# Row-half logits, a dense stage that also sums the adjacency, and one program for closing and spreading, in a one-core graph network on Trainium2

## The chip, the cores and the metric

The kernel runs on one core of one Trainium2 chip. Its engines work from instruction streams of their own and meet at semaphores: TensorE (PE, with its weight loads PEld), VectorE (DVE), ScalarE (ACT), GpSimd (POOL), and SyncE (SP), which here only issues transfers (DMAs) between device memory and the on-chip memory. The metric is device microseconds (us) of one execution.

## The reference, cut to what matters

N = 2048 nodes, D = 512 features, adj a 2048 x 2048 matrix of zeros and ones. Four residual layers follow each other, each on h = relu(layernorm(x)):

```
x += GAT(h, adj)                      # 8 heads, then a four-layer dense network
x += diffusion(h, adj)                # two steps; gamma and beta scale its layernorm
x += adj @ (Dinv (adj + adj.T + 2I)/2 Dinv) @ h
x += adj @ (h @ weight) + bias

# diffusion, for each of two steps
logits = (Xa@W1) @ W2 @ (Xa@W3).T     # 2048 x 2048, contracts over 64
A = softmax of the logits kept by top-p 0.9, row by row
Xf = R @ Xf;  Xa = A @ Xa;  Z += Xf @ U1[s] + Xa @ U2[s]
Y = X + Z;  result = layernorm(Y) * gamma + beta
```

## The kernel before

Rows are worked in 16 tiles of 128. `project` and `attend` make the first layer's heads; the change leaves them alone. Each stage is a block in which every engine has its own program in a written order; a block ends when all engines have come to its end.

`dense` (L597) runs the four-layer network in four chunks `c` of 512 columns. PE makes layers 1 to 3 (L674, L680, L684), each waiting for ACT's copy of the one before, then layer 4 of four tiles into banks 3 to 6 (L691). DVE waits until POOL has added `b4` to all 16 tiles of x (L636, `dve.wait_ge(biased, NT)`), then adds bank to x (L663) and takes row statistics (L665). PE's layer 4 of a chunk waits for the four L663 of the chunk before, since the banks are the same. SP stores x1 in four pieces of 1 MB (L627).

`queries` makes keys and queries of the diffusion; `keys` holds 2048 columns on 64 partitions, and DVE's loop is a `walk` with a hardware loop.

`diffuse_first` (L928) and `diffuse_second` (L1260) run the two steps in turns `p`, written by `turns`: p = -1, 0, 1 in line, p = 2 to 13 as six rounds of a hardware loop with two turns each, the rest in line. PE's turn p works on the product of tile p-1 (transposes L1180/L1570, `multiply` L1188/L1578), makes the logits of tile p+2 (L1165/L1555), spreads tile p (L1206/L1615) and sends a vote (L1256/L1630) to DVE. The logits are four matmuls into four banks, one row group of 64 partitions:

```
for k in range(4):
    last = pe.matmul(ps_logits[:, k * BANK:(k + 1) * BANK], q_ring[0:64, lane, :],
                     keys[:, k * BANK:(k + 1) * BANK], start=True, stop=True)
last.then_inc(logits, 1)
```

DVE's turn finds the top-p cut of tile p (`refine`): in the first step `pick` (L1038) finds candidates of tile p+2 from the logits, in the second a `MAX8` search, `decide_cut` (L1384 to L1389, with ACT's sums L1501 and L1507) and `row_max` (L1365). The vote leads to `dve.If` (L1079/L1445) around a fallback that is seldom taken; behind it `cut_done` lets PE and ACT start the next turn. L1395 and L1398 are among the first instructions of a turn of DVE in the second step; L1076 and L1442 read the vote.

`close_diffusion` (L1634) loads y and x1 whole, measures y (L191), makes the constants of all 16 tiles at once (`norm_constants`, a block of its own), then ACT centres (L1674), POOL adds `beta` to x1 (L1681), DVE multiplies by gamma (L1688), adds (L1693) and measures (L1697); SP stores x2; `norm_constants` again; then `normed_halves`: ACT writes the normalised tile as f32 and f16 (L1736, L1737), DVE the rest as f16 (L1745). All 16 tiles pass one block before any enters the next.

`spread_propagate_convolve` (L1749) starts after it. For the eight first tiles of output, in eight banks, PE adds twice the own rows (L1799) and then, tile by tile of `j`, 16 matmuls with `mean[:, j]` (L1809), where `mean` = adj + adj.T, made by DVE just ahead (L1942) from adj, loaded tile by tile. The other eight output tiles follow (L1822), then propagation (L1837, with a per-tile layernorm L1964 to L1971 and L1924/L1926 on POOL) and the last layer (L1881).

Of the kernel before, what the change touches and what calls it, by code (L numbers as in the profile page):

```python
# [143 lines left out]
def queries_of(q_rows, t):  # L144

    return q_rows[bass.ts(t, P), :][0:64, 0:P]

# [449 lines left out]
def dense(nc, m, x, b1, b2, b3, w4, b4, x1_rows):  # L597
# [7 lines left out]
    b1_sb, b2_sb, b3_sb, b4_sb = m.f32(116, 2), m.f32(116.125, 1), m.f32(116.25, 2), m.f32(117, D)  # L605
    with ExitStack() as ctx:
# [6 lines left out]
        stats_done, stored = sem("stats_done"), sem("stored")  # L613
        block = ctx.enter_context(nc.Block())

        @block.sync
        def _(sp):
            with nc.allow_non_contiguous_dma(reason="bias columns"):
                sp.dma_start(b1_sb, columns(b1)).then_inc(b_in, 16)
                sp.dma_start(b2_sb, columns(b2)).then_inc(b_in, 16)  # L620
                sp.dma_start(b3_sb, columns(b3)).then_inc(b_in, 16)
            sp.dma_start(b4_sb, on_all(b4)).then_inc(b_in, 16)
            sp.dma_start(w4_sb, w4.rearrange("(k p) n -> p k n", p=P)).then_inc(w_in, 16)
            sp.dma_start(x_sb, rows(x)).then_inc(x_in, 16)
            def turn(c):
                sp.wait_ge(x1_done, c * 4 + 4)
                sp.dma_start(rows(x1_rows)[:, bass.ts(c, 4), :], x_sb[:, bass.ts(c, 4), :]).then_inc(stored, 16)  # L627
            repeat(sp, 4, turn)
            sp.wait_ge(stored, 64)

        @block.gpsimd
        def _(pool):
# [4 lines left out]
            repeat(pool, NT, turn)  # L637

# [18 lines left out]
        @block.vector  # L657
        def _(dve):
            dve.wait_ge(biased, NT)
            def turn(c):  # L660
                for i in range(4):
                    dve.wait_ge(l4_done, c * 4 + i + 1)
                    dve.tensor_tensor(x_sb[:, c * 4 + i, :], x_sb[:, c * 4 + i, :], m.bank(3 + i), ALU.add).then_inc(x1_done, 1)  # L663
                    dve.wait_ge(x1_done, c * 4 + i + 1)
                    dve.bn_stats(m.stats[:, c * 4 + i, :], x_sb[:, c * 4 + i, :]).then_inc(stats_done, 1)  # L665
            repeat(dve, 4, turn)
# [54 lines left out]
def queries(nc, m, t_w1, t_w2, t_w3, q_rows):  # L721
# [3 lines left out]
    keys, query = m.f32(128, N, parts=64), m.f32(136, N, parts=64)  # L725
    h_t, w1_t, w2_sb, ring = m.f32(144, 2, KT, P), m.f32(156, D, parts=64), m.f32(148, 64, parts=64), m.f32(150, 2, D)
    step = m.norm
    with ExitStack() as ctx:
# [40 lines left out]
        def _(dve):  # L769
# [13 lines left out]
            def keep(t):  # L783
                dve.wait_ge(qk_done, t + 1)
                dve.tensor_scalar(query[:, bass.ts(t, P)], ps_qk[0:64, 0:P], 0.0, None, ALU.add).then_inc(qk_kept, 1)
                dve.tensor_scalar(keys[:, bass.ts(t, P)], ps_qk[64:P, 0:P], 0.0, None, ALU.add).then_inc(qk_kept, 1)
            walk(dve, tile, 2)
# [140 lines left out]
def diffuse_first(nc, m, u_keep, u_next, q_in, q_out, v_rows, xf_rows, y_out):  # L928
# [4 lines left out]
    keys, next_keys = m.f32(128, N)[0:64, :], m.f32(128, N)[64:P, :]  # L933
# [11 lines left out]
    q_stage = q_ring[64:P, 0, :]  # L945
# [15 lines left out]
    with ExitStack() as ctx:  # L961
# [21 lines left out]
        def _(sp):  # L983
            def turn(p, lane, group):
                if isinstance(p, int) and p == -1:
                    for t in range(2):
                        sp.dma_start(q_ring[0:64, t, :], queries_of(q_in, t)).then_inc(q_landed[t], 16)
# [3 lines left out]
                if exists(p, 2) and exists(p, 0):  # L991
                    sp.wait_ge(logits, p + 1)
                    sp.dma_start(q_ring[0:64, lane, :], queries_of(q_in, p + 2)).then_inc(q_landed[lane], 16)
# [37 lines left out]
        def _(dve):  # L1031
            links = []

            def pick(t, lane):
                dve.wait_ge(logits, t + 1)
# [70 lines left out]
        def _(act):  # L1106
# [7 lines left out]
            def turn(p, lane, group):  # L1114
# [37 lines left out]
                if exists(p, -1):  # L1152
                    act.wait_ge(qk_done, p)
                    act.activation(next_keys[:, tile_rows(p - 1)], ps_t[1][64:P, 0:P], ACT.Copy).then_inc(qk_kept, 1)
                    wait(act, q_stored, (p - 1) * 16)
                    act.activation(q_stage, ps_t[1][0:64, 0:P], ACT.Copy).then_inc(qk_kept, 1)
            turns(act, turn, NT + 1)

        @block.tensor
        def _(pe):  # L1160
            def make_logits(t, lane, loads):
                pe.wait_ge(q_landed[lane], loads * 16)
# [97 lines left out]
def diffuse_second(nc, m, u_first, u_second, q_in, v_rows, xf_rows, y_in, y_out):  # L1260
# [3 lines left out]
    keys = m.f32(128, N)[64:P, :]  # L1264
# [34 lines left out]
    with ExitStack() as ctx:  # L1299
# [20 lines left out]
        def _(sp):  # L1320
            def turn(p, lane, group):
                if isinstance(p, int) and p == -1:
                    for t in range(2):
                        sp.dma_start(q_ring[64:P, t, :], queries_of(q_in, t)).then_inc(q_landed[t], 16)
# [5 lines left out]
                if exists(p, 2) and exists(p, 0):  # L1330
                    sp.wait_ge(logits, p + 1)
                    sp.dma_start(q_ring[64:P, lane, :], queries_of(q_in, p + 2)).then_inc(q_landed[lane], 16)
# [27 lines left out]
        def _(dve):  # L1360
            links = []

            def row_max(t, lane):
                dve.wait_ge(logits, t + 1)
# [113 lines left out]
            turns(dve, turn, NT)  # L1478
# [71 lines left out]
        def _(pe):  # L1550
            def make_logits(t, lane, loads):
                pe.wait_ge(q_landed[lane], loads * 16)
                wait(pe, exp_done, t)
                for k in range(4):
                    last = pe.matmul(ps_logits[:, k * BANK:(k + 1) * BANK], q_ring[64:P, lane, :],  # L1555
                                     keys[:, k * BANK:(k + 1) * BANK], start=True, stop=True)
                last.then_inc(logits, 1)
# [76 lines left out]
def close_diffusion(nc, m, y_rows, x1_rows, x2_rows, gamma, beta, adj, adj_landed):  # L1634

    y, x = m.f32(64, NT, D), m.f32(96, NT, D)
    gamma_sb, beta_sb = m.f32(192, D), m.f32(194, D)
    step = m.norm
    with ExitStack() as ctx:
        def sem(name):  # L1640
            return ctx.enter_context(nc.semaphore("F_" + name))

        y_in, x_in, g_in, stats_done = [sem(f"y_in{c}") for c in range(4)], sem("x_in"), sem("g_in"), sem("stats_done")
        block = ctx.enter_context(nc.Block())

        @block.sync
        def _(sp):
            for c in range(4):
                sp.dma_start(y[:, 4 * c:4 * c + 4, :], rows(y_rows)[:, 4 * c:4 * c + 4, :]).then_inc(y_in[c], 16)
            sp.dma_start(x, rows(x1_rows)).then_inc(x_in, 16)  # L1650
            sp.dma_start(gamma_sb, on_all(gamma)).then_inc(g_in, 16)
            sp.dma_start(beta_sb, on_all(beta)).then_inc(g_in, 16)
            for t in range(4):
                sp.dma_start(m.f32(160, 4, N)[:, t, :], adj[tile_rows(t), :]).then_inc(adj_landed[t], 16)
            sp.wait_ge(x_in, 16)
            sp.wait_ge(g_in, 32)

        @block.vector
        def _(dve):
            measure_chunks(dve, y, y_in, m.stats, stats_done)  # L1660
    norm_constants(nc, m, "F1")
    with ExitStack() as ctx:
        def sem(name):
            return ctx.enter_context(nc.semaphore("G_" + name))

        centred, scaled, shifted, x_done, stats_done, x_stored = (sem("centred"), sem("scaled"), sem("shifted"), sem("x_done"),
                                                                  sem("stats_done"), sem("x_stored"))
        block = ctx.enter_context(nc.Block())

        @block.scalar  # L1670
        def _(act):
            act.activation(m.scratch[:, 0:1], m.minus_half[:, :], ACT.Identity)
            def turn(t):
                act.activation(y[:, t, :], y[:, t, :], ACT.Identity, scale=column(step[:, 4, :], t),  # L1674
# [381 lines left out]
```

## Time and profile before

| what | value |
|---|---|
| median of 3 timed runs | 2547.86 us (2547.61 to 2548.58) |
| profiled execution, its own time | 2549.74 us |
| span of the profiled execution | 2547.9 us, granted clock 0.92 of full |
| PE busy | 2093.3 us (82%) |
| DVE busy | 1512.6 us (59%) |
| ACT busy | 1074.8 us (42%) |
| POOL busy | 279.8 us (11%) |
| transfers | 117.83 MB, mean 46 GB/s |

The profiled execution's time is its span and about 1.8 us around it. The busy shares are means over stages with different limits, so the stages have to be read one by one. By the first and last instructions of each, the stages lie at: dense 588.6 to 687, queries 687 to 739, first step 739 to 1304, second step 1304 to 2032, closing 2032 to 2139, the first eight output tiles of the spreading 2139 to 2200, the rest to the end at 2547.9.

### The profile page before, as it was taken

Reading aid. Unit: us, or ns where it says so; the run is one execution under the profiler, and the core shown is the slowest. Engines: PE = TensorE matmul, PEld = TensorE weight load, DVE = VectorE, ACT = ScalarE, POOL = GpSimd, SP = SyncE. Lnnn points to the kernel's source line nnn. Section 1 sums busy time; section 2 is a strip of 40 time slices with the busy share of each in tenths; the row PEclk is TensorE's granted clock in tenths of the full one; section 3 lists DMA queues with packets and bytes.
Section 4 is the critical chain, followed back from the end, with each engine's and each line's share of the span. In section 5 each row is a group of like instructions: output and inputs, shape, how many; then the busy total and the mean of one; then the engine's idle time right before and its main releaser. Section 6 shows DMA issues by size and latency. Waiting matters only on the chain. (4 is left out here: it accounts for less than half of the span.)

```text
span 2547.9 us, 31252 instructions
## 1 busy us (share of the span) xinstructions
PE 2093.3 (82%) x9099; PEld 928.3 (36%) x9099; DVE 1512.6 (59%) x4253; ACT 1074.8 (42%) x1263; POOL 279.8 (11%) x399
## 2 busy tenths in 40 slices
PE   3969999997668999999956787877878704999999
PEld 2532222222343444444423333333333301444444
DVE  4138999982256666666517878787878576212210
ACT  2437777761132222222337666666767113211100
POOL 0001111113010111111100000000000040000030
PEclk9979999998878999999977999998989956999999
DMA  5420001002110000000050000000000164120001
GB/s 206 149 80 1 34 1 33 1 0 95 54 43 15 28 23 27 26 23 27 31 188 1 19 10 18 9 18 10 14 14 17 37 231 163 52 87 0 0 25 41
DMA packets 51009, 117.83 MB, mean 46 GB/s; under 512 B 4856, under 2 KB 9848, under 8 KB 46776
## 3 DMA queue, kind: packets, MB, share of 16 engines
q1 hardware_dynamic: 50592, 115.97, 12.6%
q10 hardware_dynamic: 288, 0.52, 0.1%
q14 instruction: 95, 0.78, 0.1%
q8 instruction: 34, 0.56, 0.1%
HBM read 86.00 MB, written 30.47 MB: 46 GB/s over the span
## 5 line engine op out<-in xcount | busy, mean ns | idle before, releaser
L526 DVE SCALAR_TENSOR_TENSOR arena<-arena,scratch 128x1024 f32<-128x1024 f32 x256 | 312.8, 1285 | 38.1 <-ACT arena L503 38.1
L503 ACT ACTIVATE arena<-arena,scratch 128x1024 f32<-128x1024 f32 x256 | 273.5, 1140 | 93.9 <-PE banks L575 83.9
L569 PE MATMUL banks<-arena,scratch 128*64 128x512 f32 x1024 | 240.4, 609 | 33.2 <-DVE arena L526 26.4
L1578 PE MATMUL banks<-arena 128*128 128x512 f16 x768 | 178.7, 386 | 16.8 <-DVE arena L1372 16.6
L1501 ACT ACTIVATE scratch<-arena 128x2048 int8<-128x2048 f32 x80 | 160.2, 2002 | 74.5 <-DVE arena L1389 72.1
L1188 PE MATMUL banks<-arena 128*128 128x512 f16 x768 | 175.3, 382 | 13.2 <-DVE arena L1049 13.2
L1507 ACT ACTIVATE scratch<-arena 128x2048 int8<-128x2048 f32 x80 | 160.1, 2002 | 2.1
L569 PEld LDWEIGHTS banks<-arena,scratch 128*64 128x64 f32 x1024 | 68.8, 138 | 201.5 <-issue 140.8
L1615 PE MATMUL banks<-arena 128*128 128x512 f16 x512 | 118.4, 391 | 16.5 <-ACT arena L1527 16.5
L575 PE MATMUL banks<-arena,ones 128*32 128x512 f32 x1024 | 123.1, 598 | 0.0
L1206 PE MATMUL banks<-arena 128*128 128x512 f16 x512 | 118.2, 385 | 1.6 <-ACT arena L1141 1.6
L1188 PEld LDWEIGHTS banks<-arena 128*128 128x128 f16 x768 | 74.4, 98 | 114.4 <-DVE arena L1049 19.6
L1578 PEld LDWEIGHTS banks<-arena 128*128 128x128 f16 x768 | 74.9, 99 | 111.2 <-DVE arena L1372 26.1
L1837 PE MATMUL banks<-arena 128*128 128x512 f16 x512 | 113.0, 379 | 0.0
L1881 PE MATMUL banks<-arena 128*128 128x512 f16 x512 | 110.7, 379 | 0.0
L1570 PE MATMUL banks<-eye,arena 128*128 128x128 f32 x256 | 49.8, 345 | 66.6 <-DVEq L1451 66.6
L1799 PE MATMUL banks<-arena 128*128 128x512 f16 (+1 forms) x32 | 10.6, 463 | 112.4 <-DVE arena L1938 112.4
L1049 DVE SCALAR_TENSOR_TENSOR arena<-banks,arena 128x512 f16<-128x512 f32 x64 | 42.8, 689 | 90.4 <-ACT arena L1112 90.4
L491 POOL COPY scratch<-arena 128x256 f32 (+1 forms) x64 | 60.4, 944 | 324.1 <-PE banks L575 324.1
L1555 PE MATMUL banks<-arena 64*128 64x512 f32 x128 | 69.6, 691 | 31.6 <-ACT arena L1512 24.5
L1165 PE MATMUL banks<-arena 64*128 64x512 f32 x128 | 69.6, 691 | 22.8 <-ACT arena L1118 14.2
L1038 DVE MAX8 arena<-banks 128x8 f32<-128x64 f32 x512 | 68.7, 225 | 26.4 <-issue 26.4
(309 smaller groups left out, 3419.9 us busy)
## 6 DMA issues: line engine op xcount, KB each, us to landing
arena<-in_adj_t SPq DMA_DIRECT2D x16, 1024.0 KB, 4.8
arena<-in_adj SPq DMA_DIRECT2D x16, 1024.0 KB, 7.5
arena<-u_rows SPq DMA_DIRECT2D x4, 2048.0 KB, 9.5
x_rows<-arena SPq DMA_DIRECT2D x8, 1024.0 KB, 4.3
y_rows<-arena SPq DMA_DIRECT2D x32, 256.0 KB, 2.0
arena<-in_x SPq DMA_DIRECT2D x4, 1024.0 KB, 14.1
arena<-in_x SPq DMA_DIRECT2D x1, 4096.0 KB, 15.8
arena<-in_u SPq DMA_DIRECT2D x4, 1024.0 KB, 11.9
```

Source lines behind the costliest of these rows:

```text
L503: act.activation(weights[:, slot * 4 + q, :], u_all[r % 2][:, q, :], ACT.Exp, bias=bias).then_inc(exp_done, 1)
L526: dve.scalar_tensor_tensor(w, w, d_at(m.dst_floor, t, quad * 4 + q), m.adj_t[:, t, half * HALF:(half + 1) * HALF], ALU.max, ALU.mult).then ...
L569: pe.matmul(ps_sum[pair][64 * q:64 * q + 64, c * BANK:(c + 1) * BANK], own[:, slot, (2 * pair + q) * HD:(2 * pair + q + 1) * HD], weights[ ...
L575: last = pe.matmul(ps_den[32 * q:32 * q + 32, c * BANK:(c + 1) * BANK], m.ones[:, :], weights[:, slot * 4 + q, c * BANK:(c + 1) * BANK], s ...
L1188: last = pe.matmul(ps_x, at[:, g % 2, a, j * P:(j + 1) * P], xf[:, 4 * g + j, b, :], start=first and a == b, stop=final and a == 1)
L1206: pe.matmul(ps_x, m.adj_t[:, j, tile_rows(p)], xf[:, j, k, :], start=j == 0 and k == 0, stop=False)
L1501: act.activation(junk, e_of[nxt], ACT.Sign, bias=of(nxt, NEG_C), accum_out=of(nxt, SIGNS)).then_inc(signed, 1)
L1507: act.activation(junk, e_of[nxt], ACT.Relu, bias=of(nxt, NEG_C), accum_out=of(nxt, RELUS)).then_inc(passed, 1)
L1578: last = pe.matmul(ps_x, at[:, g % 2, a, j * P:(j + 1) * P], v[:, 4 * g + j, b, :], start=first and a == b, stop=final and a == 1)
L1615: pe.matmul(ps_x, m.adj_t[:, j, tile_rows(p)], xf[:, j, k, :], start=j == 0 and k == 0, stop=False)
L1837: last = pe.matmul(m.bank(2 + lane), m.adj_t[:, j, bass.ts(t, P)], spread[:, j, k, :], start=j == 0 and k == 0, stop=j == NT - 1 and k == 1)
L1881: last = pe.matmul(m.bank(lane), m.adj_t[:, j, bass.ts(t, P)], halves[:, j, k, :], start=j == 0 and k == 0, stop=j == NT - 1 and k == 1)
```

## The change

- **Logits in row halves.** Keys of columns 0 to 1023 lie on partitions 0 to 63, those of 1024 to 2047 on 64 to 127; the queries are loaded twice, once on either half. The four matmuls of a tile alternate between the halves, each into its own bank, and each raises `logits`, so that waiters wait for four.
- **ACT's loop in the first step** is written as two loops of two rounds with p = 8, 9 in line between them, since the place of the next keys changes at p = 9.
- **DVE's loops** in `queries` and in the second step are written out in line.
- **The adjacency sum** moves to `dense`: adj is loaded there tile by tile (3 slots), DVE adds, SP stores `mean_rows` as f16; `beta` is added there too, by POOL into a ring from which x1 is stored tile by tile.
- **Closing** is gone as blocks. The spreading block loads y, x1 and mean tile by tile (4 slots) and normalises tile by tile on DVE, ACT and POOL; PE takes each tile `j` as its source is ready. POOL multiplies by gamma.

```diff
 # diffuse_first, diffuse_second: logits, queries
-                for k in range(4):
-                    last = pe.matmul(ps_logits[:, k * BANK:(k + 1) * BANK], q_ring[0:64, lane, :],
-                                     keys[:, k * BANK:(k + 1) * BANK], start=True, stop=True)
-                last.then_inc(logits, 1)
+                for c in range(2):
+                    for half in range(2):
+                        last = pe.matmul(ps_logits[:, (2 * half + c) * BANK:(2 * half + c + 1) * BANK],
+                                         q_ring[64 * half:64 * half + 64, lane, :],
+                                         keys[64 * half:64 * half + 64, c * BANK:(c + 1) * BANK], start=True, stop=True)
+                        last.then_inc(logits, 1)
...
-                    sp.dma_start(q_ring[0:64, lane, :], queries_of(q_in, p + 2)).then_inc(q_landed[lane], 16)
+                    for part in (0, 64):
+                        sp.dma_start(q_ring[part:part + 64, lane, :], queries_of(q_in, p + 2)).then_inc(q_landed[lane], 16)
 # diffuse_second, DVE
-            turns(dve, turn, NT)
+            for p in range(-1, NT + 1):
+                turn(p, p % 2, p // 2)
 # dense, SP
+            for t in range(3):
+                load(t)
             sp.dma_start(x_sb, rows(x)).then_inc(x_in, 16)
...
+            for c in range(4):
+                for t in range(4 * c, 4 * c + 4):
+                    sp.wait_ge(added, t + 1)
+                    sp.dma_start(mean_rows[tile_rows(t), :], mean[:, t % 2, :]).then_inc(mean_stored[t % 2], 16)
+                    if t + 3 < NT:
+                        load(t + 3)
+                for t in range(4 * c, 4 * c + 4):
+                    sp.wait_ge(shifted, t + 1)
+                    sp.dma_start(x1_rows[tile_rows(t), :], x1[:, t % 4, :]).then_inc(stored[t % 4], 16)
 # dense, POOL: after the 16 additions of b4
+                pool.tensor_tensor(x1[:, lane, :], x_sb[:, t, :], beta_sb, ALU.add).then_inc(shifted, 1)
 # dense, DVE
-            dve.wait_ge(biased, NT)
...
+            for c in range(4):
+                for t in range(4 * c, 4 * c + 4):
+                    dve.wait_ge(adj_landed[t % 3], 16 * (t // 3 + 1))
+                    wait(dve, mean_stored[t % 2], 16 * (t // 2))
+                    dve.tensor_tensor(mean[:, t % 2, :], adj_in[:, t % 3, :], m.adj_t[:, t, :], ALU.add).then_inc(added, 1)
+                for t in range(4 * c, 4 * c + 4):
+                    dve.wait_ge(l4_done, t + 1)
+                    dve.wait_ge(biased, t + 1)
...
 # close_spread_propagate_convolve: SP, PE, ACT, POOL, DVE
+            for t in range(NT):
+                if t >= 4:
+                    keep_rows(t - 4)
+                sp.dma_start(y[:, t % 4, :], y_rows[tile_rows(t), :]).then_inc(rows_in[t % 4], 16)
+                sp.dma_start(x1[:, t % 4, :], x1_rows[tile_rows(t), :]).then_inc(rows_in[t % 4], 16)
...
+                sp.dma_start(mean[:, t, :], mean_rows[tile_rows(t), :]).then_inc(mean_in[t % 4], 16)
...
+            for j in range(NT):
+                pe.wait_ge(source_low, j + 1)
+                pe.wait_ge(mean_in[j % 4], 16 * (j // 4 + 1))
...
+            for s in range(NT + 3):
+                if s >= 3:
+                    rectify_source(s - 3)
+                if s < NT:
+                    centre(s)
...
+            for s in range(NT + 2):
+                if s < NT:
+                    root_y(s)
+                if 1 <= s < NT + 1:
+                    scale(s - 1)
+                if s >= 2:
+                    root_x2(s - 2)
...
+            for s in range(NT + 4):
+                if s < NT:
+                    measure_y(s)
+                if 3 <= s < NT + 3:
+                    shift_x2(s - 3)
+                if s >= 4:
+                    source_lower(s - 4)
+                if 2 <= s < NT + 2:
+                    add_residual(s - 2)
+                    measure_x2(s - 2)
+                if s < NT:
+                    shift_y(s)
```

`keep_rows` stores x2 of a tile once it is done; `measure_*` is a `bn_stats` and a `bn_aggr`; `root_*` is POOL's power of the variance (for x2 also a product with the degree's root); `shift_*` is one small DVE instruction; `centre` is ACT's first pass, `scale` POOL's product with gamma, `add_residual` DVE's sum with x1, `rectify_source` two passes of ACT (f32 and f16), `source_lower` DVE's f16 rest.

## Rows read from the trace of the kernel before

**Rows 1.** Windows by stage: time, each engine's busy time, granted clock, DMA share, rate.
```profile
core 0: us, PE busy (x) PEld busy (x) DVE busy (x) ACT busy (x) POOL busy (x), PEclk, DMA share, GB/s
588.60:687.00 98.40, 76.52 (x160) 31.00 (x160) 21.81 (x32) 13.97 (x21) 19.59 (x16) 0.93 0.26 93
739.00:1304.00 565.00, 525.06 (x2176) 252.15 (x2176) 324.52 (x1367) 152.71 (x257) 69.05 (x112) 0.96 0.08 29
1304.00:2032.00 728.00, 562.03 (x2176) 263.81 (x2176) 548.58 (x2143) 465.24 (x497) 46.56 (x112) 0.89 0.08 27
2032.00:2139.00 107.00, 0.00 (x0) 0.00 (x0) 65.12 (x97) 34.46 (x51) 32.18 (x18) 0.50 0.43 162
2139.00:2200.20 61.20, 60.99 (x273) 27.23 (x274) 37.04 (x20) 2.79 (x6) 0.00 (x0) 0.96 0.51 206
```

**Rows 2.** Costliest groups by line, from the page: busy us, mean ns, idle before.
```profile
L569 PE MATMUL banks<-arena,scratch 128*64 128x512 f32 x1024 | 240.4, 609 | 33.2 <-DVE arena L526 26.4
...
L1165 PE MATMUL banks<-arena 64*128 64x512 f32 x128 | 69.6, 691 | 22.8 <-ACT arena L1118 14.2
```

**Rows 3.** Timeline of PE, logits of one tile: start, length, instruction, idle before.
```profile
741.14 7.19 PE L1165 MATMUL banks<-arena 64*128 64x512 f32 x8 [8.64 <-DMA arena<-q_rows]
...
1001.15 3.70 PE L1165 MATMUL banks<-arena 64*128 64x512 f32 x8
```

**Rows 4.** Timeline of DVE, reading the vote at p = 12, 13, 14.
```profile
1177.14 0.14 DVE L1076 TENSOR_SCALAR arena<-banks 1x1 int32<-1x1 f32 x1 [4.16 <-PE banks L1256]
...
1209.94 0.14 DVE L1076 TENSOR_SCALAR arena<-banks 1x1 int32<-1x1 f32 x1 [4.15 <-PE banks L1256]
...
1239.72 0.14 DVE L1076 TENSOR_SCALAR arena<-banks 1x1 int32<-1x1 f32 x1 [7.67 <-PE banks L1256]
```

**Rows 5.** Waits of the second step: total us, times, longest.
```profile
PE banks L1570 <- DVEq L1451: 66.6, 16, 4.5
...
DVE arena L1395 <- issue: 23.6, 5, 4.9
...
DVE arena L1365 <- PE banks L1555: 10.0, 2, 7.9
...
DVE arena L1398 <- issue: 9.0, 5, 2.0
```

**Rows 6.** Timeline of DVE, first instruction of turns p = 2, 3 and 14.
```profile
1419.73 0.21 DVE L1395 TENSOR_SCALAR arena<-arena 128x1 f32<-128x1 f32 x1 [1.20 <-DVEq L1449]
...
1461.17 0.21 DVE L1395 TENSOR_SCALAR arena<-arena 128x1 f32<-128x1 f32 x1 [1.41 <-DVEq L1449]
...
1939.21 0.21 DVE L1395 TENSOR_SCALAR arena<-arena 128x1 f32<-128x1 f32 x1 [1.56 <-DVEq L1449]
```

**Rows 7.** One tile's normalisation in the timeline of DVE.
```profile
2266.69 0.69 DVE L1966 BATCH_NORM_STATS2 stats<-arena 128x6 f32<-128x512 f32 x1
2267.42 0.18 DVE L1968 BATCH_NORM_AGGREGATE arena<-stats 128x2 f32<-128x6 f32 x1
2268.61 0.16 DVE L1971 SCALAR_TENSOR_TENSOR norm<-arena,norm 128x1 f32<-128x1 f32 x1 [1.01 <-POOL norm L1926]
```

**Rows 8.** Groups by line within 2064 to 2089.5, where POOL adds beta.
```profile
L1681 POOL TENSOR_TENSOR arena<-arena 128x512 f32 (+1 forms) x16 | 26.3, 1682 | 0.7 <-POOLq L699 0.7
L1693 DVE TENSOR_TENSOR arena<-arena (+1 forms) x7 | 12.2, 1747 | 0.0
```

**Rows 9.** Group by line: the adjacency sum.
```profile
L1942 DVE TENSOR_TENSOR arena<-arena 128x2048 f16<-128x2048 f32 (+1 forms) x16 | 36.1, 2290 | 2.5 <-DMA arena<-in_adj 2.2 <-issue 0.2
```

**Rows 10.** Timeline of the dense stage: POOL's 16 additions, two chunks' layer 4.
```profile
607.24 19.59 POOL L636 TENSOR_TENSOR arena<-arena 128x512 f32<-128x512 f32 x16 [50.13 <-DMA arena<-in_x]
...
653.73 7.13 PE L691 MATMUL banks<-arena 128*128 128x512 f32 x16 [0.92 <-ACT arena L654]
...
674.16 7.13 PE L691 MATMUL banks<-arena 128*128 128x512 f32 x16 [0.92 <-ACT arena L654]
```

**Rows 11.** DMA issues on the page: count, KB each, us to landing.
```profile
arena<-in_x SPq DMA_DIRECT2D x1, 4096.0 KB, 15.8
```

More of the change, by code:

```diff
@@ L146, in queries_of, with keys_of @@
     return q_rows[bass.ts(t, P), :][0:64, 0:P]
+def keys_of(keys, t):
+    part = 64 * (t // (NT // 2))
+    return keys[part:part + 64, (t % (NT // 2)) * P:(t % (NT // 2) + 1) * P]
 def column(table, t):
@@ L594, in _, with dense @@
                 walk_round(pe, r, body, None, close, signal_end)
-def dense(nc, m, x, b1, b2, b3, w4, b4, x1_rows):
+def dense(nc, m, x, b1, b2, b3, w4, b4, beta, adj, x1_rows, mean_rows):
     x_sb = m.f32(64, NT, D)
@@ L623, in _, with load @@
             sp.dma_start(w4_sb, w4.rearrange("(k p) n -> p k n", p=P)).then_inc(w_in, 16)
-            sp.dma_start(x_sb, rows(x)).then_inc(x_in, 16)
[L625 to L629, printed above, removed]
+            sp.dma_start(beta_sb, on_all(beta)).then_inc(beta_in, 16)
+            def load(t):
+                sp.dma_start(adj_in[:, t % 3, :], adj[tile_rows(t), :]).then_inc(adj_landed[t % 3], 16)
+            for t in range(3):
+                load(t)
+            sp.dma_start(x_sb, rows(x)).then_inc(x_in, 16)
+            for c in range(4):
[7 more added lines that the diff above has]
+                    sp.dma_start(x1_rows[tile_rows(t), :], x1[:, t % 4, :]).then_inc(stored[t % 4], 16)
+            for lane in range(4):
+                sp.wait_ge(stored[lane], NT // 4 * 16)
+            for lane in range(2):
+                sp.wait_ge(mean_stored[lane], NT // 2 * 16)
         @block.gpsimd
@@ L1034, in pick @@
             def pick(t, lane):
[L1035 removed]
+                dve.wait_ge(logits, t * 4 + 4)
                 dve.memset(held, 0.0)
@@ L1551, in make_logits @@
             def make_logits(t, lane, loads):
-                pe.wait_ge(q_landed[lane], loads * 16)
+                pe.wait_ge(q_landed[lane], loads * 32)
                 wait(pe, exp_done, t)
[L1554 to L1557, printed above, removed]
+                for c in range(2):
+                    for half in range(2):
+                        last = pe.matmul(ps_logits[:, (2 * half + c) * BANK:(2 * half + c + 1) * BANK],
+                                         q_ring[64 * half:64 * half + 64, lane, :],
+                                         keys[64 * half:64 * half + 64, c * BANK:(c + 1) * BANK], start=True, stop=True)
+                        last.then_inc(logits, 1)
             def turn(p, lane, group):
@@ L2018, in program @@
         attend(nc, m, u_rows, g_w1, g_w2, g_w3)
-        dense(nc, m, x, g_b1, g_b2, g_b3, g_w4, g_b4, x1_rows)
+        dense(nc, m, x, g_b1, g_b2, g_b3, g_w4, g_b4, beta, adj, x1_rows, mean_rows)
         norm_constants(nc, m, "D0")
@@ L2024, in program @@
         diffuse_second(nc, m, u1_0, u1_1, q1_rows, v_rows, xf_rows, y1_rows, y2_rows)
-        adj_landed = [ctx.enter_context(nc.semaphore(f"adj_ahead{k}")) for k in range(4)]
-        close_diffusion(nc, m, y2_rows, x1_rows, x2_rows, gamma, beta, adj, adj_landed)
-        spread_propagate_convolve(nc, m, adj, adj_landed, x2_rows, c_w, c_b, out)
+        close_spread_propagate_convolve(nc, m, mean_rows, y2_rows, x1_rows, x2_rows, gamma, c_w, c_b, out)
 def kernel(x, adj, L0_gnn_W, L0_gnn_a1, L0_gnn_a2, L0_gnn_W1, L0_gnn_b1, L0_gnn_W2, L0_gnn_b2, L0_gnn_W3, L0_gnn_b3,
```

290 lines of the change are left out of this document (145 added, 145 removed).

## The prediction

> **What bounds the kernel now.** I read the windows by stage first [rows 1], then in each stage the groups and waits of the engine that is busiest there. There are four cases. In the first step PE is busy for 525 of 565 us. In the second step DVE has 549 of 728 us and PE 562, so the waits have to say who holds whom: PE waits 66.6 us for DVE's `cut_done` in 16 turns [rows 5], 4.2 us each, so DVE sets the turn. In the closing, PE does nothing for 107 us while the 16 tiles pass from block to block; then PE is full for 61.2 us [rows 1]. In the dense stage a chunk takes 674.16 - 653.73 = 20.4 us on PE's chain, and DVE is busy for only 21.8 of 98.4 us [rows 1, 10].
>
> **Closing and spreading: minus 87.** Today both together take 107.0 + 61.2 = 168.2 us [rows 1]. Afterwards a tile's passes are staggered over five steps of DVE and PE follows. One step of DVE in the middle holds two row measures, each 0.73 us from statistics to aggregate and about 0.2 for the aggregate [rows 7], two passes over 512 columns, 0.7 each with what lies around them (like the statistics' 0.69), and two small ones of 0.2: 1.9 + 1.4 + 0.4 = 3.7 us. POOL's step: its two powers, 1.01 us each as DVE waits for them [rows 7], and the product with gamma, 1.68 us by the addition of beta beside a working DVE [rows 8]: 3.7. PE's: 61.2 / 16 = 3.8 [rows 1]. Transfers: y, x1, x2 and mean are 1.31 MB, and 206 GB/s at a share of 0.51 [rows 1] means some 404 GB/s when full: 3.2 us. Four resources end almost together, so the step is longer than the longest. DVE's two-input passes also suffer beside POOL, 1.75 us for L1693 where the same pass alone takes 0.7 [rows 8]; POOL runs a wide product for a third of the step, so I add 0.6 to DVE and take 4.3 us. The total: 3 us until the first rows land, four filling steps of 3.1 (12.5), twelve full steps (51.6), four draining steps of 2.6 (10.5), and PE's last 16 matmuls (3.4): 81 us, 168 - 81 = 87 less. At 3.8 a step, PE's own pace, it is 93 less; with both wide DVE passes at 1.75, so 3.7 + 2.1 = 5.8 a step, 69 less. The sum with adj is no gain here: DVE made it in 36.1 us [rows 9] beside PE's 61.
>
> **Logits, first step: minus 31.** A tile's four matmuls take 3.70 us at full clock, of which 3.42 till the next can start, and 7.19 at half clock at the stage's start [rows 3]. On two row groups, with alternating order, two could run at once. No row here shows row groups side by side. Column groups do: 512 matmuls of L569 (two records each) on two column groups have 240.4 us, 0.47 each, while the 64 of L1165 have 69.6, 1.09 each [rows 2]; that factor is 2.3, part of it clock. I take two at once, 1.71 us less a turn; the ends are 0 and 1.71. PE is the bound there: turn p = 14, which makes no logits, is 29.78 us against 32.80 for p = 13 [rows 4], so nearly all of the 3.42 comes back, and DVE's slack at the vote, 4.15 us, outlasts the 1.71. Thirteen turns give 22 us. At the start logits of tiles 0, 1 and 2 follow each other at half clock with the pick and the exponential between: 3 x 3.4 = 10, less 0.5 for the second query transfer and 0.5 where DVE's pick ends last: 9. The added increments, the second small transfer per turn on SP and ACT's longer code lie beside PE's 31 us turn: nothing; were ACT late by one reload of code as DVE is in the second step [rows 5], 5 us.
>
> By the Trainium skill, page "TensorE: Matmul & The Clock Gate", part 3 on packing, four row tiles of 32 gave a measured 3.07 times, not 4. As an estimate from that page's 77 per cent, a pair would save 1.2 us instead of 1.71 a turn and the whole would come out about 7 us later; the full overlap of column groups in this trace speaks for the larger value.
>
> **Second step: minus 25.** At five returns of DVE's hardware loop L1395 waits 23.6 / 5 = 4.7 us and L1398 another 9.0 / 5 = 1.8 [rows 5]; in turns already in line the first is 1.2 to 1.6 and the second absent [rows 6]. So 5 x (4.7 - 1.4 + 1.8) = 25 us of stalls go. The check by turns: twelve turns from p = 2 take 1939.21 - 1419.73 = 519.5 us, and at the pace of turn 2, 41.44 [rows 6], they would take 497: 22 less. I take 22, the ends being 0 (new code late at every turn) and 25. ACT's and PE's own loops return too, but both wait for `cut_done` then (PE 4.2 us [rows 5]). The shorter logits gain nothing within turns, as `row_max` waited only twice, both at the start [rows 5]; there the first logits at half clock save 3.
>
> **Queries: minus 1** for the loop, by the same reading, between 0 and 2.
>
> **Dense stage: plus 14.** DVE gets 16 x 2.29 = 36.6 us of sums [rows 9]. Its idle time (76 of 98 us [rows 1]) could hide all of it. But transfers grow from 8.4 to 33.6 MB, which at 93 / 0.26 = 358 GB/s [rows 1] is 94 us in a stage of 98. Three adj tiles (3.1 MB, 9 us) now stand ahead of x, which lands 15.8 us after issue today [rows 11] and frees POOL at 607 [rows 10], so x1 begins at about 622 instead of 627, but behind sums 2 and 3, which need a store queued behind x; no gain there. Then SP, in order, waits for POOL's beta of tiles 0 to 3, behind POOL's 16 additions of b4 (20 us at least [rows 10], some 26 beside DVE), until about 647; only then go the stores that sums 6 and 7 wait for. Chunk 1's x1 thus ends near 660 instead of 642; afterwards chunks take 18 to 20 us (four sums 9.2, x1 5.5, a store and a load behind four x1 stores), about PE's 20.4. The last x1 is done near 697 against 683. Ends: minus 7 (all hidden, and the additions waited for one by one), plus 45 (all the sums and x's 9 us laid bare).
>
> **Sum.** -87 - 31 - 25 - 1 + 14 = -130. The profiled execution took 2549.74 us, 1.9 above the median; 130 off it gives 2419.7, off the median of 2547.86 gives 2418.
>
> **The rivals.** (a) Row groups don't run together (no row here shows it; the column groups speak against it): 31 + 3 less of gain, 2452. (b) The dense stage is bound by its transfers and orders: +45 instead of +14, 2449. For it speaks 94 us of transfers at full rate; against it, that the chain of PE gives time. (c) The written-out loop doesn't do what it says: the code of each turn comes as late as behind a loop's return. Then 22 us stay away, 2440; turns p = 1 to 3 in line speak against it [rows 6]. (d) Slower than before: the four-slot pipeline runs one tile at a time, since every engine waits in written order for the others. A tile's own chain is two measures 1.9, two powers 2.0, shifts 0.4, ACT's three passes 2.4, gamma 1.7, two DVE passes 1.4, PE 3.8 and a load of about 3: 16.6 us; 16 of them are 266 against 168, so 98 more, and with -43 for the rest 2603. It decides from a step of (168 + 43) / 16 = 13.2 us. For it: five crossings per tile; against it: the staggered order, in which each wait is for something of the step before.
>
> **How the numbers follow.** My forecast 0.70, (a) 0.13, (b) 0.09, (c) 0.05, (d) 0.03. The forecast's own range is 2400 to 2436 (steps of 3.8 to 5.8, dense -3 to +24). With (a), (b) and (c) the 8 in 10 reaches from 2396 to 2454. Below 0.2%, about what a measurement of this kernel can tell from no change, lie hardly any cases: faster 0.96, same 0.01, slower 0.03.
>
> **What would show it.** Eight records of logits in about 1.9 us instead of 3.70 and votes 31 us apart; no wait of L1395's successor above 1.6; source tiles 4.3 us apart with PE's 16 matmuls between; the dense stage ending near 701, with sums 6 and 7 late behind x1's stores. It is wrong if votes stay 32.8 apart, if the source tiles come over 6 us apart, or if dense grows by more than 25.

## The result, and the profile after

The changed kernel takes 2427.2 us (median of four runs, 2423.5 to 2429.4) against 2547.7: a ratio of 0.9526 with an interval of 0.9514 to 0.9538, some 120 us less. The forecast was 2418, with 2396 to 2454 as the range. The profiled execution is the fastest of the four, 2423.5 us with a span of 2421.6; stage by stage it stands to the one before like this (each stage from its first instruction to the next stage's, us):

| stage | before | after | change | forecast |
|---|---|---|---|---|
| up to the dense stage | 588.7 | 587.7 | -1.0 | 0 |
| dense | 98.4 | 119.5 | +21.1 | +14 |
| queries | 52.1 | 49.8 | -2.3 | -1 |
| first step | 564.9 | 534.2 | -30.7 | -31 |
| second step | 728.0 | 696.3 | -31.7 | -25 |
| closing and first eight output tiles | 168.1 | 86.1 | -82.0 | -87 |
| the rest | 347.8 | 348.0 | +0.2 | 0 |
| span | 2547.9 | 2421.6 | -126.3 | -130 |

So the sum is near, 4 us off in this profile and 9 by the medians, but it holds two steps that missed by 7 us to either side and one by 5; that they nearly cancel is luck. The windows of the changed kernel, to be read against [rows 1]; columns: window, length, busy time of each engine, granted clock, DMA share, GB/s:

```profile
core 0: us, PE busy (x) PEld busy (x) DVE busy (x) ACT busy (x) POOL busy (x), PEclk, DMA share, GB/s
587.67:707.20 119.53, 78.45 (x160) 31.70 (x160) 61.58 (x49) 13.95 (x21) 47.81 (x32) 0.86 0.78 290
757.00:1291.20 534.20, 491.80 (x2176) 239.40 (x2176) 323.55 (x1368) 152.44 (x258) 69.01 (x112) 0.97 0.09 31
1291.20:1987.50 696.30, 523.47 (x2176) 250.18 (x2176) 547.95 (x2143) 464.23 (x497) 49.78 (x112) 0.89 0.08 29
1987.50:2009.10 21.60, 0.01 (x1) 0.04 (x2) 11.39 (x26) 5.67 (x8) 10.12 (x19) 0.50 0.91 301
2009.10:2073.60 64.50, 61.72 (x273) 26.43 (x274) 47.36 (x107) 34.52 (x47) 44.27 (x78) 0.97 0.67 230
```

The rows are the dense stage, the two steps, the closing until PE's first matmul of the spreading, and from there to the end of eight output tiles. In the dense stage the DMA share has gone from 0.26 to 0.78. The second step's DVE is as busy as before (548) in 32 us less: what went was waiting. And of the 107 us in which PE stood still, 21.6 are left.

The first step, timeline of PE (logits of one tile) and of DVE (reading the vote at p = 12, 13, 14), for [rows 3, 4]:

```profile
759.61 3.79 PE L1219 MATMUL banks<-arena 64*128 64x512 f32 x8 [9.35 <-DMA arena<-q_rows]
...
999.99 1.99 PE L1219 MATMUL banks<-arena 64*128 64x512 f32 x8
```

```profile
1165.94 0.14 DVE L1114 TENSOR_SCALAR arena<-banks 1x1 int32<-1x1 f32 x1 [4.12 <-PE banks L1311]
...
1197.02 0.15 DVE L1114 TENSOR_SCALAR arena<-banks 1x1 int32<-1x1 f32 x1 [4.06 <-PE banks L1311]
...
1226.79 0.15 DVE L1114 TENSOR_SCALAR arena<-banks 1x1 int32<-1x1 f32 x1 [7.67 <-PE banks L1311]
```

Eight records of logits take 1.99 us where they took 3.70, and the votes are 31.1 apart. DVE still waits 4.1 for the vote: PE is the bound as before.

The second step's waits (total us, times, longest), for [rows 5]; L1452 is the turn's first instruction, L1395 before:

```profile
PE banks L1630 <- DVEq L1508: 62.0, 16, 4.3
...
DVE arena L1443 <- ACT scratch L1565: 40.9, 21, 2.0
...
DVE arena L1452 <- DVEq L1506: 16.9, 15, 1.3
```

No turn's first instruction waits for its code ("issue") any more; all 15 wait 1.1 us on average, for the branch around the fallback. PE still waits for DVE's cut in every turn, so DVE's turn is still the pace; inside it DVE's largest wait is, as before (36.3 us in all), the one for ACT's second sum, up to 2.0 us at a time.

The dense stage, timelines of GpSimd, SyncE, VectorE and TensorE, for [rows 10]:

```profile
614.75 27.80 POOL L661 TENSOR_TENSOR arena<-arena 128x512 f32<-128x512 f32 x16 [58.40 <-DMA arena<-in_x]
...
643.79 3.98 SPq L650 DMA_DIRECT2D x_rows<-arena  x4
...
651.23 2.29 DVE L695 TENSOR_TENSOR arena<-arena 128x2048 f16<-128x2048 f32 x1 [17.13 <-DMA mean_rows<-arena]
656.58 2.29 DVE L695 TENSOR_TENSOR arena<-arena 128x2048 f16<-128x2048 f32 x1 [3.06 <-DMA mean_rows<-arena]
...
663.47 9.35 PE L726 MATMUL banks<-arena 128*128 128x512 f32 x16 [15.14 <-DVE arena L699]
```

This is the lateness that the prediction described: POOL's 16 additions of `b4` (8.2 us longer beside the sums), then its beta, SP's four x1 stores at 643.8, and only behind them the stores of sums 4 and 5 for which sums 6 and 7 wait 17.1 and 3.1 us, and PE 15.1 for the x1 behind those.

### The profile page after: what moved, and what is told of

Read it like the earlier page. It is cut to its first block and busy times, and to the rows that moved or that the text cites. A ratio compares the mean times of both kernels' runs of the same rounds, so it can differ in the third digit from the quotient of the medians.

```text
span 2421.6 us, 29999 instructions
## 1 busy us (share of the span) xinstructions
PE 2022.5 (84%) x9099; PEld 901.4 (37%) x9099; DVE 1507.1 (62%) x4286; ACT 1075.8 (44%) x1261; POOL 333.2 (14%) x493
## 5 line engine op out<-in xcount | busy, mean ns | idle before, releaser
L1243 PE MATMUL banks<-arena 128*128 128x512 f16 x768 | 175.2, 381 | 12.5 <-DVE arena L1087 12.5
L1638 PE MATMUL banks<-arena 128*128 128x512 f16 x768 | 173.8, 379 | 0.1
L1675 PE MATMUL banks<-arena 128*128 128x512 f16 x512 | 115.8, 385 | 40.9 <-ACT arena L1585 40.9
L1261 PE MATMUL banks<-arena 128*128 128x512 f16 x512 | 116.9, 382 | 1.6 <-ACT arena L1179 1.6
L1805 PE MATMUL banks<-arena 128*128 128x512 f16 x512 | 113.0, 379 | 0.0
L1849 PE MATMUL banks<-arena 128*128 128x512 f16 x512 | 110.7, 379 | 0.0
L1675 PEld LDWEIGHTS banks<-arena 128*128 (+1 forms) x512 | 49.6, 99 | 101.9 <-issue 38.7
L1778 PE MATMUL banks<-arena 128*128 128x512 f16 x256 | 59.6, 388 | 29.7 <-DVE arena L1989 29.7
L1413 POOL TENSOR_TENSOR arena<-arena 128x512 f32<-128x512 f32 x16 | 20.2, 1265 | 441.6 <-DVE arena L1488 417.8
L1682 PE MATMUL banks<-arena 128*128 128x512 f32 x128 | 61.2, 622 | 21.3 <-DVE arena L1488 16.8
```

The lines of the kernel that those rows point to most:

```text
L1243: last = pe.matmul(ps_x, at[:, g % 2, a, j * P:(j + 1) * P], xf[:, 4 * g + j, b, :], start=first and a == b, stop=final and a == 1)
L1261: pe.matmul(ps_x, m.adj_t[:, j, tile_rows(p)], xf[:, j, k, :], start=j == 0 and k == 0, stop=False)
L1638: last = pe.matmul(ps_x, at[:, g % 2, a, j * P:(j + 1) * P], v[:, 4 * g + j, b, :], start=first and a == b, stop=final and a == 1)
L1675: pe.matmul(ps_x, m.adj_t[:, j, tile_rows(p)], xf[:, j, k, :], start=j == 0 and k == 0, stop=False)
L1805: last = pe.matmul(m.bank(2 + lane), m.adj_t[:, j, bass.ts(t, P)], spread[:, j, k, :], start=j == 0 and k == 0, stop=j == NT - 1 and k == 1)
L1849: last = pe.matmul(m.bank(lane), m.adj_t[:, j, bass.ts(t, P)], halves[:, j, k, :], start=j == 0 and k == 0, stop=j == NT - 1 and k == 1)
```

## The experiments

Times of stages are from each run's profile, in us; seven profiles of the changed dense stage as it stands give 119.5 to 123.0, so differences under some 3 us there are not told apart. The dense stage of before took 98.4 and 100.5 us in its two profiles (the second is experiment 12's).

**1. The changed kernel again.**

> The changed kernel itself, once more, as the yardstick of this set. Its four runs so far lie between 2423.5 and 2429.4 us, a spread of 0.24%, where those of the kernel before lie within 0.05%. Theory A: the new spread comes from the two stages that now wait for transfers (dense, closing), so a second profile differs from the first by more than 1 us only there. Theory B: it comes from the granted clock, so the first or the second step or the output tiles differ as well. In either case the median is expected between 2423 and 2431.

Measured: 2427.1 (2426.4 to 2428.5). Against the first profile, the dense stage is 1.9 longer (121.5), everything else under 1. That is theory A for the dense stage, not for the closing (+0.3). The kernel before spread as widely, though, once more of its runs were there (2545.8 to 2549.4 in this set); the narrow 0.05% were few runs.

**2. The second step's loop put back.**

```diff
-            for p in range(-1, NT + 1):
-                turn(p, p % 2, p // 2)
+            turns(dve, turn, NT)
```

> The changed kernel with VectorE's second-step loop as a hardware loop again, everything else as changed. Theory A (the loop's returns cost what the waits of before said: 4.7 us ahead of the turn's first instruction and 1.8 ahead of its fourth at five returns): the second step grows from 696 to 718 to 722 us, the whole to about 2449 to 2453. Theory B (the second step became shorter by the logits or by something else, and the code comes as late in line as behind a return): the second step grows by less than 8 us, the whole stays under 2436.

Measured: 2440.3; second step 707.6. Both theories missed: the loop costs 11, not 22 and not under 8. Its waits on DVE:

```profile
DVE arena L1452 <- issue: 24.0, 5, 4.9
...
DVE arena L1452 <- DVEq L1506: 11.6, 10, 1.6
```

The five late returns are there with 4.8 us each, but the 9.0 us at the turn's fourth instruction [rows 5] are not. Experiments 5, 9 and 12 look for the rest.

**3. The order of the logits.**

```diff
-                for c in range(2):
-                    for half in range(2):
+                for half in range(2):
+                    for c in range(2):
```

> The changed kernel with the four logits matmuls of a tile in the order group 0, group 0, group 1, group 1 in place of alternating (same rows, same banks, same transfers). Theory A (two row groups run side by side only where their matmuls follow each other in the written order): one of two pairs is lost, 0.85 us a tile; eight records take about 2.8 us in place of 1.99, votes are 31.9 us apart in place of 31.0, the first step is 11 to 14 us longer, the whole about 2440. Theory B (the order does not matter): 1.99 us stays and the time within 3 us of the control. Theory C (nothing overlaps unless every neighbour alternates): 3.7 us, votes 32.7 apart, the whole about 2453.

Measured: 2428.0, first step 534.7: theory B. PE's timeline:

```profile
910.23 1.99 PE L1219 MATMUL banks<-arena 64*128 64x512 f32 x8
```

The matmuls of the two row groups overlap whether neighbours alternate or not: in this order too the eight records start in pairs, 13 ns apart.

**4. x1 stored one chunk later.** `keep_x1(c)` holds the three removed lines, for the four tiles of chunk c.

```diff
-                for t in range(4 * c, 4 * c + 4):
-                    sp.wait_ge(shifted, t + 1)
-                    sp.dma_start(x1_rows[tile_rows(t), :], ...)
+                if c >= 1:
+                    keep_x1(c - 1)
+            keep_x1(3)
```

> The changed kernel with only SyncE's order in the dense stage changed: the four stores of x1 of a chunk are queued one chunk later, behind the next chunk's sum stores and loads. Theory A (order: sums 6 and 7 wait 17 us for two stores that stand behind x1's four, whose data GpSimd gives only at 643, and TensorE then waits 15 us for VectorE's x1): that wait goes, chunk 1's x1 ends near 648 in place of 664, the dense stage takes 104 to 108 us in place of 119.5, and the whole 2411 to 2416. Theory B (rate: 33 MB at 290 GB/s and a share of 0.78 bound the stage whatever the order): dense stays within 4 us of 119.5 and the whole at 2423 to 2431.

Measured: 2414.9; dense 110.3: theory A in the whole, the stage 2 us above its range. PE's second wait is gone:

```profile
650.68 7.13 PE L731 MATMUL banks<-arena 128*128 128x512 f32 x16 [0.92 <-ACT arena L691]
```

Chunk 1's x1 now ends at 647.2 (664.1 in the change). But the x1 stores, let go at 651.4 by POOL, delay sum 10 by 7.4 us one chunk further on.

**5. Whole logits.** The functions of `keys`, `make_logits` and their transfers as before; the written-out loops stay.

> The changed kernel with the logits as before (all four banks on one row group, one transfer of queries per tile, keys on 64 partitions), with VectorE's loops in the second step and the queries still written out. With the loop put back the second step took 707.6 us against 696.3, so the loop gave 11 there and not 22. Theory A (the rest of the 32 us that the second step lost is the shorter logits): the second step here is 714 to 718 us, the first 564 to 565, the whole 2474 to 2480. Theory B (as predicted, the logits give 3 us in the second step, and the written-out loop gives over 20 as long as the logits are long): the second step is 700 to 706 us, the whole 2459 to 2467.

Measured: 2459.8; first step 564.2, second 698.2: theory B, and more than it said. With the loop written out, the halved logits are worth some 2 us in the second step (698.2 to 696.3); turns p = 2 to 13 take 40.6 to 41.3 us with either. Without the halved logits the second step has still gone from 728.0 to 698.2; between these two lie the written-out loop and the code around it.

**6. x ahead of adj.** Experiment 4 with `sp.dma_start(x_sb, ...)` ahead of the first three `load(t)`.

> The changed kernel with x's load put ahead of the first three loads of adj, on top of the x1 stores one chunk later (which gave a dense stage of 110.3 us). Theory A (x lands 8 us later than before because it stands behind the three, and the first sums' stores wait behind x): b4's additions start near 608 in place of 616, sums 2 and 3 near 610, the dense stage takes 101 to 105 us and the whole 2405 to 2410. Theory B (33 MB of transfers now set the stage, in whatever order): 108 to 112 us and the whole 2412 to 2418.

Measured: 2411.8; dense 106.9. The additions of `b4` do begin at 606.3 and sum 2 at 615.0, but they then take 36.0 us (27.8 in the change, 32.0 in experiment 4), and sum 2 was expected at 610: 3.4 of the expected 5 to 9 us come, between the theories.

**7. First rows ahead of the means.** `fetch_rows` loads y and x1 of a tile (and gamma behind tile 0's), `fetch_mean` its mean.

```diff
-                wait(sp, mean_in[t % 4], 16 * (t // 4))
-                sp.dma_start(mean[:, t, :], mean_rows[tile_rows(t), :]).then_inc(mean_in[t % 4], 16)
+            for t in range(4):
+                fetch_rows(t)
...
+            for t in range(4):
+                fetch_mean(t)
```

> The changed kernel with only the first loads of the closing stage reordered: y and x1 of tiles 0 to 3 and gamma ahead of the first four means, in place of a mean (512 KB) after each tile's rows. The first source tile is now done 21.5 us after the first load, against 15.5 predicted. Theory A (the pipeline's filling waits for rows that stand behind the means: VectorE waits 9.2 us for them): the first matmul of the spreading comes 16 to 18 us after the first load in place of 21.6, the stage takes 81 to 83 us in place of 86, the whole 2422 to 2424. Theory B (the filling is the chain VectorE, GpSimd, ScalarE of a tile, the rows are in time anyway): within 1.5 us of 86 and of the control.

Measured: 2422.3; from the first load to PE's first matmul 19.7, the stage 84.1: between the theories. Three profiles have this order of loads, with 19.6 to 20.0 up to that matmul; nine have the order of the change, with 20.8 to 23.1. So rows standing behind means were some 2 of the 6 us by which the filling was too long.

**8. Both reorderings.**

> Both reorderings of transfers together: in the dense stage x first and the x1 stores one chunk later, in the closing stage the first rows ahead of the means. If they act in separate stages and both theories A hold, dense takes 101 to 105 us, closing and spreading 81 to 83, the whole 2401 to 2406. If dense is bound by its transfers and the filling by the engines, the whole is 2412 to 2416.

Measured: 2410.9 (ratio 0.9464, interval 0.9448 to 0.9480): dense 109.0, closing and first output tiles 84.4. The time lies between the two expected ranges. The median is the lowest of the complete kernels that were run, 16 us under the change, but its 0.9 us under experiment 6 is within the spread of the dense stage, which took 2 us longer here with the same code.

**9. Whole logits and the loop.**

> The changed kernel with whole logits and with VectorE's second-step loop as a hardware loop: the second step's program is that of the kernel before, the code around it that of the changed one. Second steps so far: 728.0 us before (whole, loop), 707.6 (halves, loop), 698.2 (whole, written out), 696.3 (halves, written out). Theory A (with the loop, the shorter logits let TensorE and ScalarE catch up after a late return, so they are worth 20 there, and only 2 without it): 724 to 730 us. Theory B (where the loop's code lies decides how late it comes, as the 1.8 us stalls at the fourth instruction of before are missing with halves and loop): 707 to 714 us. First step 564 to 565 in both.

Measured: 2474.6; second step 713.5: theory B. The program of the second step that took 728.0 in the kernel before takes 14.5 less here. Timeline of DVE, first instruction of a turn behind a return and of the next:

```profile
1528.65 0.21 DVE L1431 TENSOR_SCALAR arena<-arena 128x1 f32<-128x1 f32 x1 [4.95 <-issue]
...
1567.41 0.22 DVE L1431 TENSOR_SCALAR arena<-arena 128x1 f32<-128x1 f32 x1 [1.08 <-DVEq L1485]
```

The return is as late as ever, but the turn behind it takes 38.8 us; before it was 41.0 to 43.0 with the stall at the fourth instruction. A late return alone is partly given back: on the mean of the five, two turns take 45.6 + 38.8 = 84.4 us, 82 in line, for a return some 4 us late. ACT works on meanwhile, and DVE waits 32.2 us in all for ACT's second sums where it waits 39.0 in experiment 5.

**10. Three tiles of adj.** Experiment 6 with `load(t + 3)` left out: 13 of the 16 tiles of adj are never loaded, and their sums are made from the first three, so the output is not the reference's.

> The kernel with x first and x1 stores one chunk later, where only the first three of the 16 tiles of adj are loaded and the sums after them take the same three again: 13.6 of 34.6 MB of transfers left out, every instruction of the engines kept. Theory A (what is left of the dense stage's growth, 107 to 109 us against 98.4 before, is the transfers, whose share is 0.86): dense 98 to 101 us, the whole 2402 to 2406. Theory B (it is the engines: sums and additions on VectorE and GpSimd slow each other, GpSimd's 16 additions of b4 taking 36 us in place of 20): 105 to 109 us, the whole 2409 to 2413.

Measured: 2408.7; dense 103.7, between the theories, at a DMA share of 0.54 in place of 0.87. Transfers explain 3 of the 8 us that experiment 6 left above the old 98.4; the other 5 are there with 13.6 of 34.6 MB left out.

**11. x1 ahead of sums.** On top of experiment 8, with a fifth round for the last sum:

```diff
-                for t in range(4 * c, 4 * c + 4):
+                for t in range((0, 1, 5, 10, 15)[c], (1, 5, 10, 15, NT)[c]):
```

> Both reorderings of transfers, and on VectorE in the dense stage one sum ahead of chunk 0's x1, 4, 5 and 5 ahead of the next ones and one behind the last, in place of 4 ahead of each. Theory A (TensorE's second chunk waits 4.6 us for chunk 0's x1, which stands behind sums 2 and 3): that wait goes, dense takes 102 to 105 us, the whole 2403 to 2407. Theory B (the transfers set the stage, so the wait only moves to a later chunk): dense 106 to 110 us, the whole 2409 to 2413.

Measured: 2413.0; dense 111.5: theory B, 1.5 us above its range for the stage. PE has no wait for x1 left and is done by 671.6, but the last x1 stands behind sum 14:

```profile
677.38 2.74 DVE L699 TENSOR_TENSOR arena<-arena 128x2048 f16<-128x2048 f32 x1 [4.80 <-DMA mean_rows<-arena]
680.04 0.67 DVE L703 TENSOR_TENSOR arena<-arena,banks 128x512 f32<-128x512 f32 x1
```

**12. The kernel before, with DVE's loop of the queries written out.**

```diff
-            walk(dve, tile, 2)
+            for t in range(NT):
+                tile(t, t % 2, t // 2)
```

> The kernel before, with one edit: VectorE's loop over the tiles in the queries written out. Everything of the second step is as before, whole logits and the loop; only its code lies some instructions further on. The same second-step program took 728.0 us in the kernel before and 713.5 in the changed kernel's surroundings, where the 1.8 us stalls at the fourth instruction after a return are missing. Theory A (the place of the loop's code decides): the second step changes by several us with this edit, to 712 to 722, with the 1.8 us stalls gone or moved to another instruction, and the whole takes 2531 to 2541. Theory B (something else in the surroundings, the data's place or what runs before): the second step stays at 726 to 730, the whole at 2545 to 2549, the queries giving 1 to 2.

Measured: 2531.9 against 2547.9 (0.9935, 0.9918 to 0.9952). The queries give 2.6; the second step, of which nothing was changed, takes 708.0 in place of 728.0. Its waits on DVE, and two turns:

```profile
DVE arena L1396 <- issue: 20.6, 5, 4.2
...
DVE arena L1396 <- DVEq L1450: 13.6, 10, 1.5
```

```profile
1504.83 0.21 DVE L1396 TENSOR_SCALAR arena<-arena 128x1 f32<-128x1 f32 x1 [4.19 <-issue]
...
1543.89 0.21 DVE L1396 TENSOR_SCALAR arena<-arena 128x1 f32<-128x1 f32 x1 [1.42 <-DVEq L1450]
```

Theory A, and past its range: returns 4.1 late instead of 4.7, no stall at the fourth instruction (L1399 here), and turns of 39.1 behind a return. Moving the loop's code a little way on is worth 20 us in the second step, with no work added to it or taken from it.

## Why the prediction was right or wrong

**First step, minus 31: right in size and place.** A turn went from 32.71 us to 31.02 (eleven turns from p = 2 to 13 in each trace), 1.69 where 1.71 was taken, and the start from 47.8 to 39.2 us at the first vote, 8.6 where 9 was taken. Undoing it alone, with ACT's loop that goes with it, gives 564.2 (experiment 5). That the order has to alternate, which the step took along, is not so (experiment 3).

The figure for four row tiles in the Trainium skill, page "TensorE: Matmul & The Clock Gate", part 3, from which the prediction estimated 1.2 us a turn, does not carry over to this pair: it saves 1.69 of 1.71 us, and the measurement decides. The same part of the Trainium skill calls matmuls a strict queue without reordering; by that, as the expectation of experiment 3 reckoned, grouping them should have cost 0.85 us a tile, and the run measured the same 1.99 us in either order.

**Second step, minus 25: direction right, the step mis-sized and its split wrong.** Six second steps:

| logits | DVE's loop | code around | second step |
|---|---|---|---|
| whole | loop | before | 728.0 |
| whole | loop | before, queries written out | 708.0 |
| whole | loop | after | 713.5 |
| halves | loop | after | 707.6 |
| whole | written out | after | 698.2 |
| halves | written out | after | 696.3 |

The logits' 3 us were right (3.3 at the start: 39.6 to 36.3 us before the first turn), and with the loop written out the shorter logits do nothing within turns. With the loop they are worth 5.9 (713.5 to 707.6); whether some of that is again the place of the code, no run tells. Writing the loop out was taken as 22, with 25 as the most; with the code around it, it gave 30. The term of the sum that was mis-sized is "the pace of turn 2, 41.44": that turn carries small waits of its own, and in line the pace is 40.97 (twelve turns from 1404.5 to 1896.2), 5.6 us less over twelve. The failing idea behind the step is that all the stalls belong to the loop. The five returns do; the stalls of 1.8 us behind them, and with them some 4 us of waits for ACT (36.3 us in all before, 32.2 in experiments 9 and 12), go with where the loop's code happens to lie. Against the same loop in a better place the written-out one gains 15 (713.5 to 698.2) or 10 (708.0), not 30. Experiment 12 leaves the second step's program as it was and changes only the code ahead of it on DVE, so that decides. Whether it is the place itself or something else that the code ahead leaves behind, and what makes a place good, was not tried.

The Trainium skill, page "Runtime: NRT & Kernel Launch", section "Instruction fetch mechanics", has it that code is fetched ahead in sequence and that a taken branch out of the part held has to wait for a fetch. The trace agrees in what shows: five returns late by 4.1 to 5.1 us, none in the written-out loop.

**Closing and spreading, minus 87: the step and the drain right in size for other reasons, the filling too short.** The twelve steps took 4.20 us each, 4.3 having been taken:

```profile
2008.29 0.69 DVE L1989 TENSOR_TENSOR arena<-arena 128x512 f16<-128x512 f32 x1
...
2058.69 0.68 DVE L1989 TENSOR_TENSOR arena<-arena 128x512 f16<-128x512 f32 x1
```

(source tiles 0 and 12 in the timeline of DVE). But the 0.6 us a step that the prediction added for wide DVE passes slowed by POOL did not arise there: in these twelve steps the wide passes took 0.69 us each, near the 0.7 taken without POOL. DVE's one-column instruction L1964 took 0.45 us on the mean in place of 0.16, and DVE waited for POOL and for rows (us in all, times, longest, in the same stretch):

```profile
DVE arena L1983 <- POOL arena L1926: 4.1, 8, 1.3
DVE stats L1956 <- DMA arena<-x_rows: 3.7, 5, 1.3
```

So the 4.3 was near by luck in that part. Drain and last matmuls took 14.2 for 13.9, and this is luck too: the prediction has DVE draining in steps of 2.6, but DVE was done with the last source tile at 2068.3, and PE worked through the last four tiles without a pause, 3.6 us each:

```profile
2059.43 14.33 PE L1778 MATMUL banks<-arena 128*128 128x512 f16 x64 [1.11 <-DVE arena L1989]
```

The filling took 21.5 for 15.5: rows behind means 2 us (experiment 7); POOL's first power waited until 1993.6 for gamma, 1.5 us behind the row measure it needs; and three filling steps (DVE's first shifts, 1994.5 to 2006.1) took 3.9 us each for 3.1, hardly less than full ones.

**Dense, plus 14: the mechanism right, 7 to 11 too small.** Every wait is where it was put; SP's release came at 643.8 (647 taken), chunk 1's x1 ended at 664 (660), the chunks after it were 19.9 apart (18 to 20), and the last x1 was done at 703.9 (697). The term that was mis-sized is the way from SP's release to chunk 1's x1: 13 us taken, 20.3 measured, as four x1 stores, two stores of sums and the waits of sums 6 and 7 for them follow one another. Taken apart, from 121.5 (the middle of seven profiles) down to the old 98.4: 11 us are SP's order (experiment 4), 3.4 x's place in it (6), 3.2 the transfers themselves (10), and 5.3 are left. The two middle terms are rough, as the same stage took 106.9 and 109.0 in experiments 6 and 8. What is left lies behind PE: in experiment 10 PE's last matmul ends 88.9 us into the stage (92.6 before), the last x1 is done at 96.9 (94.3), as DVE's sums stand ahead of it, and POOL's last addition of beta at 101.0, having waited for x1 stores.

**Queries, minus 1:** 2.3, or 2.6 alone (experiment 12), a little past the end of 2.

**The rivals.** (a) falls by 1.99 us; (b) would have been +45, it was +21 to +25, though once the order was mended the transfers took a small part (3 us in experiment 10); (c) falls, as DVE has no wait for code over 0.3 us left in the second step; (d) falls at a step of 4.2 us.

## What to carry to other kernels

A stall "issue" behind a loop's return can belong to the code's place as well as to the loop: here other code around it went with 14.5 us and, where nothing else was changed, 20. Before a gain is put down to an edit, move the code without the edit. A pipeline's full step came within 0.1 us of the sum of the engines' rows, though part of that by luck, while its filling needs the transfers written out one by one, and its drain a look at which engine is behind. In a list of transfers issued in written order, a store that waits for a slow engine belongs behind everything that a fast one waits for.

## What the runs showed of the hardware that was not expected

- Two row groups of TensorE overlapped fully, 1.69 of 1.71 us a tile, and the order of the four matmuls made no difference (1.99 us in both).
- A one-column DVE instruction with two inputs took 0.16 us, or up to 1.13 while POOL's wide product ran; its mean over the closing:

```profile
L1917 POOL TENSOR_TENSOR arena<-arena 128x512 f32<-128x512 f32 x16 | 20.9, 1306 | 0.0
...
L1964 DVE SCALAR_TENSOR_TENSOR norm<-arena,norm 128x1 f32<-128x1 f32 x16 | 8.6, 537 | 3.5 <-POOL norm L1913 3.5
```

  In the dense stage both sides pay: a sum takes 2.29 us alone and mostly 3.0 to 3.4 beside POOL, POOL's 16 additions 19.6 us alone and 27.8 to 36.0 beside sums. The Trainium skill, page "SBUF — State Buffer", section "Who interferes with whom", lets the two block each other for whole instructions where DVE reads two inputs on chip; these numbers agree.
- The same instructions of the second step took 728.0, 713.5 and 708.0 us, and the one edit that the last has over the first is in another stage's code.
